# The order of VectorE's two waits before the first reset total of a recurrent step

**Profiler page.** How to read it: one execution, slowest core, us unless ns; L and a number is a source line. 1 busy time by engine, 2 the same in 40 slices (tenths; PEclk the granted TensorE clock), 3 DMA queues, 4 the chain that set the end, 5 groups by cost and what they waited for, 6 DMA issues and landing times. The chain is left out here.

```text
span 1974.8 us, 125425 instructions; the slowest of 8 cores (1959.5 to 1974.8 us)
## 1 busy us (share of the span) xinstructions
PE 1817.1 (92%) x52978; PEld 1558.3 (79%) x52978; DVE 1280.8 (65%) x8351; ACT 1086.4 (55%) x6529; POOL 128.2 (6%) x90
## 2 busy tenths in 40 slices
PE   3857788899999999999999999999999999798988
PEld 3223564799999999999999999999999999445655
DVE  4566893477777777777777777776666666535752
ACT  2225883566666666666666666665555555223532
POOL 1226900000000000000000000000000000300001
PEclk9999899999999999999999999999999999898999
DMA  6202200111111112221122121114200000113211
GB/s 203 81 0 69 62 2 1 34 54 54 45 53 54 54 43 54 54 54 44 54 54 52 46 54 54 54 44 130 73 1 1 1 1 1 45 43 117 75 43 54
DMA packets 62383, 99.21 MB, mean 50 GB/s; under 512 B 6131, under 2 KB 38899, under 8 KB 61686
## 3 DMA queue, kind: packets, MB, share of 16 engines
q1 hardware_dynamic: 62198, 97.39, 17.2%
HBM read 71.68 MB, written 25.69 MB: 49 GB/s over the span
## 5 line engine op out<-in xcount | busy, mean ns | idle before, releaser
L1433 PE MATMUL gru_sum_n<-gru_state_parts,w_hh_hi 128*128 128x32 f16 x8192 | 488.3, 176 | 0.0
L1422 PE MATMUL gru_sum_n<-gru_state_parts,w_hh_lo 128*128 128x32 f16 x8192 | 488.3, 176 | 0.0
L1422 PEld LDWEIGHTS gru_sum_n<-gru_state_parts,w_hh_lo 128*128 128x128 f16 x8192 | 348.9, 96 | 0.0
L1433 PEld LDWEIGHTS gru_sum_n<-gru_state_parts,w_hh_hi 128*128 128x128 f16 x8192 | 348.9, 96 | 0.0
L1422 PE MATMUL gru_sum_rb<-gru_state_parts,w_hh_lo 128*128 128x32 f16 x4096 | 264.4, 178 | 18.1 <-DVEq L1566 7.3
L1516 ACT ACTIVATE gru_reset_gate<-gru_r_in 128x2 f32<-128x2 f32 x512 | 106.2, 207 | 284.2 <-DVE gru_r_in L1571 284.2
L1433 PE MATMUL gru_sum_za<-gru_state_parts,w_hh_hi 128*128 128x32 f16 x4096 | 257.4, 176 | 0.7
L1422 PE MATMUL gru_sum_ra<-gru_state_parts,w_hh_lo 128*128 128x32 f16 x4096 | 257.4, 176 | 0.0
L1422 PE MATMUL gru_sum_za<-gru_state_parts,w_hh_lo 128*128 128x32 f16 x4096 | 257.2, 176 | 0.0
L1433 PE MATMUL gru_sum_ra<-gru_state_parts,w_hh_hi 128*128 128x32 f16 x4096 | 257.2, 176 | 0.0
L1422 PE MATMUL gru_sum_zb<-gru_state_parts,w_hh_lo 128*128 128x32 f16 x4096 | 257.1, 176 | 0.0
(11 more groups left out here) (327 smaller groups left out, 4279.8 us busy)
## 6 DMA issues: line engine op xcount, KB each, us to landing
gru_given_w<-in_L_cond_qkv_w SPq DMA_DIRECT2D x48, 256.0 KB, 4.1
w_qk_parts<-gru_parts_w SPq DMA_DIRECT2D x32, 256.0 KB, 2.9
gru_given_w<-in_L_cond_ffn_w SPq DMA_DIRECT2D x32, 256.0 KB, 3.9
w_parts<-gru_parts_w SPq DMA_DIRECT2D x32, 256.0 KB, 3.0
dit_w_qk<-w_qk_parts SPq DMA_DIRECT2D x16, 512.0 KB, 3.6
room<-w_parts SPq DMA_DIRECT2D x2, 4096.0 KB, 16.8
edge_ada_room<-in_L_cond_ada_w SPq DMA_DIRECT2D x4, 1024.0 KB, 12.6
w_v_parts<-gru_parts_w SPq DMA_DIRECT2D x16, 256.0 KB, 3.1
```

The source lines that it names most:

```text
L1422: mm = pe.matmul(columns[:, j, 0], w_hh[1][:, k, c:c + P], parts[:, par, 0, k, :, LAST].broadcast_to([P, COPIES]), start=opens, stop=False ...
L1433: mm = pe.matmul(columns[:, j, :, 0:COPIES // 2], w_hh[0][:, k, c:c + P], parts[:, par, :, k, :, LAST].broadcast_to([P, 2, COPIES // 2]), ...
```

**Starting point.**

| what | value |
|---|---|
| time, median of 3 runs | 1981.23 us |
| time of the profiled execution | 1976.49 us |
| its span, core 4, the slowest | 1974.8 us |
| spans of the 8 cores | 1959.5 to 1974.8 us |
| granted clock, mean of each core | 0.982 to 0.988 of full speed |
| busy: TensorE, VectorE, ScalarE | 92%, 65%, 55% of the span |
| mean of one recurrent matmul (start to modelled end) | 176 ns |

**Computes.**

```python
def cell(h, x):
    gi = x @ W_ih + b_ih
    gh = h @ W_hh + b_hh
    i_r, i_z, i_n = jnp.split(gi, 3, axis=-1)
    h_r, h_z, h_n = jnp.split(gh, 3, axis=-1)
    r = jax.nn.sigmoid(i_r + h_r)
    z = jax.nn.sigmoid(i_z + h_z)
    n = jnp.tanh(i_n + r * h_n)
    h_new = (1.0 - z) * n + z * h
    return (h_new, h_new)
...
_, hs = jax.lax.scan(cell, initial_state, xs)   # 512 steps
```

**Patch.** The two waits of VectorE ahead of the first total of each step, on `grz_ready` and on `ra_sum`, change places. The same two waits with the same values stand before the same instruction; nothing else differs.

```diff
-                dve.wait_ge(grz_ready, i + 1)
                 dve.wait_ge(ra_sum, i + 1)
+                dve.wait_ge(grz_ready, i + 1)
                 total(r_in[:, A], given_gates[:, par, R_GATE, A], ra_bank).then_inc(r_in_a, 1)
```

More of the change, by code:

```diff
@@ L1581, in _ @@
                 v = turn(i + 1)
+                dve.wait_ge(ra_sum, i + 1)
                 dve.wait_ge(grz_ready, i + 1)
-                dve.wait_ge(ra_sum, i + 1)
                 total(r_in[:, A], given_gates[:, par, R_GATE, A], ra_bank).then_inc(r_in_a, 1)
```

**Outcome.** Faster: a run takes 1.5% less time than it did.

The changed kernel took 1946.85 us, the median of six runs (1942.81 to 1961.69); the kernel before took 1978.53 us in its six (1976.17 to 1982.29). The ratio is 0.9845, with a 95% interval of 0.9812 to 0.9878; between the medians it is 31.7 us, 1.6%, less.

A forecast was written before the change was run, and what follows sets the result against it. The prediction took a loop of the engines, not TensorE alone, as the bound: 512 steps times 0.045 to 0.05 us is 23 to 26 us, and 1981 less 24 gives 1957 us, range 1949 to 1983 us.

The forecast's parts named there:

- The loop is bound by the chain, not by TensorE: TensorE's opening of each step: about 0.15 us waits for the chain from the first reset total; delay there counts in full.
- The removed price, 0.05 us a step: First reset total of half A: starts 0.10 us after the last ra matmul, would start 0.05 us after it.
- The limit of the gain: High part on VectorE: follows half B's update total by about 0.1 us, so 1008.30 at the earliest instead of 1008.36.
- The way to the other side: First reset total: if the wait written last rides on the scan, 0.02 us a step, 10 us, 1991 us; slower 0.10.
- The alternative of "no change": First reset total: 0.05 us is only the model of matmul ends, time near 1981 us; within 0.3% 0.24.

**Why the prediction was right in direction and wrong in size.**

**The cause, as the runs show it.** The second of two waits written before a VectorE scan is compiled into a wait instruction of its own in front of it; the first rides on the scan. Before, the wait on TensorE's sum for the reset gate of half A, the late signal, stood second, and the first reset total (the scan that adds the given share to that sum) started 0.106 us after it; with the sum written first it starts 0.037 us after it (medians of 512 steps). That start is on the loop that carries the state from step to step, so 0.067 us came off each of 512 steps: 1327.37 us became 1293.35 us from first to last step. With a different, long met wait written first and the sum second, the kernel took 1972.42 us beside 1972.5 us of the kernel before; with the sum as its only wait, it had the changed kernel's step of 2.531 us again.

**The loop is bound by the chain, not by TensorE: right.** The prediction read 0.15 us of TensorE's waiting at each opening of a step, and took a delay of the total to count in full. It did: the total came 0.069 us earlier, the time from the start of a step's last matmul to that of the next step's first fell from 0.190 to 0.120 us, and the step fell by 0.067 us.

**The removed price, 0.05 us a step: this is the step that failed, in its size.** The prediction took 0.10 us of delay before the change and 0.05 us after it. The 0.10 us was read rightly. What it would become was read at the wrong scan. The new-gate scan of half B waits for TensorE's sum first and for ScalarE's reset gate second; it starts 0.05 us after the sum, and the prediction took that for the price of a TensorE signal written first, with the other signal long there. In the trace of the kernel before:

```profile
1007.67 0.21 ACT L1516 ACTIVATE gru_reset_gate<-gru_r_in 128x2 f32<-128x2 f32 x1 [0.51 <-DVE gru_r_in L1571]
...
1007.91 0.17 DVE L1576 TENSOR_TENSOR_SCAN gru_n_in<-gru_reset_gate,gru_sum_n 128x8 f32<-128x8 f32 x1 [0.20 <-ACT gru_reset_gate L1516]
...
1008.33 0.19 ACT L1527 ACTIVATE gru_reset_gate<-gru_r_in 128x2 f32<-128x2 f32 x1
```

The reset gate of half B ended at 1008.52 (1008.33 plus 0.19), only 0.05 us before the sum, and the scan started at 1008.62: 0.10 us after a signal written second, the very price that was to be measured. In 495 of core 4's 512 steps this distance is 0.100 to 0.103 us, also in 11 steps in which the sum had been there for 0.16 to 0.40 us. The right yardstick was in the same trace: half A's new-gate scan, whose late signal is written first, starts 0.03 us after it (1007.67 plus 0.21 is 1007.88, and it starts at 1007.91). The difference to 0.10 us is 0.07 us, and 512 times the measured 0.067 us is 34 us instead of 23 to 26.

**The limit of the gain: wrong too, by 0.02 us.** The prediction held that the high part (the first of two f16 parts) of half A's new state could not start earlier than a tenth of a microsecond behind the update total of half B (the scan ahead of its update gate), since VectorE starts such scans that far apart. In the changed kernel it starts 0.08 us behind it (1005.27 and 1005.35; 0.082 to 0.084 us in 90% of the steps), so the limit let 0.067 us through. The 0.1 us is TensorE's pace and not VectorE's: in the kernel before the two totals of half B start 0.10 us apart, and the sums of TensorE that they wait for end 0.10 us apart (1008.07 and 1008.17). The first two totals of half A start 0.083 us apart in the same kernel. The limit is now just met: the high part starts 0.038 us after ScalarE's tanh instead of 0.033 us.

**The way to the other side had the mechanism and the wrong placing.** For the case that the change makes the kernel slower, the prediction named a wait instruction that makes the scan be dispatched after the late signal, gave that role to the wait written first, and priced it at 0.02 us, for which it named no row. The compiled lists give it to the wait written second, and it costs 0.07 us. With the sum written second and any other wait first, the kernel is 32 to 34 us slower than with the sum first (1978.53 beside 1946.85 us, 1972.42 beside 1937.99 us); so the sign of the result hung on this placing. The forecast had the sign right because the rows showed 0.10 us, not because it knew which wait the scan carries. That its misread yardstick, 0.05 us, came out near the 0.037 us that the total has after the change was luck.

**The alternative of "no change", that the 0.05 us is only the model of matmul ends:** out. With the change in place and the two waits ahead of half A's new-gate scan exchanged, so that the late reset gate is written second, that scan starts 0.10 instead of 0.03 us after a recorded end of ScalarE, and the whole gain is lost: 1976.06 us beside 1972.5 us of the kernel before.

**What lies under the price** is argued and not shown. The Trainium skill (Perfetto Trace Analysis, Per-engine timelines) says that a VectorE instruction is decoded and pushed into a wait queue, where it waits for its semaphores, while an instruction that the sequencer handles alone holds the sequencer until its own wait is met. By that page the scan would still have to be decoded and pushed after a late signal met by a wait instruction. The trace agrees as far as it goes: it has the wait instruction, which starts 0.042 us after the sum's end and lasts 0.021 us, and the scan 0.044 us after the end of that. It has no rows of decoding, so what fills the 0.044 us stays open.

**What to carry to other kernels.**

Where an instruction on a loop-carried chain waits for two signals, write the wait whose signal comes last as the first one, so that the instruction itself carries it; check in the compiled list which wait the instruction carries, since the source does not show it. The price is paid only when the signal is late: the extra wait for a signal that came long ago cost nothing that the step time shows. All of this was measured at VectorE's scans, for signals of TensorE and of ScalarE; waits of other engines were not exchanged. Before a distance between a signal and a start is used as a yardstick, compute it for every signal that the instruction waits for; the one whose distance stays the same over many steps is the releaser.

**What the runs showed of the hardware that was not expected.**

- From the end of a recorded ScalarE instruction to the start of an idle VectorE's scan: 0.032 us if the scan carries the wait, 0.101 us if a wait instruction in front of it does. From a modelled matmul end: 0.037 and 0.106 us. Both differ by 0.069 us.
- A wait instruction whose signal came long ago is free here: 2.531 us a step with it and without it. It runs 0.25 us or more ahead of the scan in 95% of the steps.
- Two of VectorE's scans of 0.17 us can start 0.08 us apart (update total of half B and high part of half A's state after the change, the first two totals before it); totals that start 0.10 us apart follow sums of TensorE that end 0.10 us apart.
- TensorE's busy time can hide a wait: on core 4 it fell from 1817.1 to 1785.7 us with the same matmuls, because a matmul of 176 ns covers most of a gap of 0.19 us between two starts.
